# Values on the first loads, gate products inside the first softmax, the output product split and moved: a fused attention and FP4 feed-forward layer on 8 cores

**Trace summary.** The page is one execution under the profiler, slowest core; times in us unless marked ns, Lnnn a source line. Parts: engine busy times, 40 slices in busy tenths (PEclk is TensorE's granted clock), DMA queues, the critical chain, the costliest instruction groups (busy, mean ns, idle before and its releaser), DMA issues.

```text
span 91.9 us, 2147 instructions; the slowest of 8 cores (90.5 to 91.9 us)
## 1 busy us (share of the span) xinstructions
PE 85.3 (93%) x759; PEld 69.9 (76%) x759; DVE 60.4 (66%) x151; ACT 43.7 (48%) x158; POOL 36.2 (39%) x54
## 2 busy tenths in 40 slices
PE   5997699999999899999999989999999999999940
PEld 5996599896356454736477879999999999999930
DVE  0007727004997998889726887889987877775560
ACT  5000005032994798907140836755477657767300
POOL 5002300000003300669670237888988885530220
PEclk9999999999999999999999999999999999999998
DMA  2999999999989993000000000000000000000033
GB/s 39 303 220 243 297 291 360 348 314 360 297 267 304 322 247 98 0 4 7 0 4 4 0 0 7 4 0 0 0 0 7 4 0 0 0 7 0 0 91 105
DMA packets 4047, 10.46 MB, mean 114 GB/s; under 512 B 428, under 2 KB 832, under 8 KB 3904
## 3 DMA queue, kind: packets, MB, share of 16 engines
q1 hardware_dynamic: 3812, 10.06, 36.4%
q10 hardware_dynamic: 220, 0.20, 0.7%
HBM read 9.86 MB, written 0.41 MB: 112 GB/s over the span
## 4 chain that ended last, share of the span: by engine, by line
PE 80%; DMA 8%; SPq 3%; DVE 2%; issue 2%; DVEq 1%; POOL 1%
PE psum L1064 18%; PE psum L1047 15%; DMA ctx_wk_sb<-in_ctx_wk 8%; PE psum L926 8%; PE psum L883 8%; PE psum L932 8%; PE psum L846 6%; PE psum L835 3%; PE psum L898 3%; PE psum L1075 2%; PE psum L919 2%; PE psum L875 2%; SPq L274 2%; PE psum L1081 1%; PE psum L947 1%
## 5 line engine op out<-in xcount | busy, mean ns | idle before, releaser
L1064 PE MATMUL psum<-hidden,wdn 128*128 128x200 f32 (+1 forms) x104 | 18.1, 319 | 0.0
L1047 PE MATMUL psum<-mT_hi,codes_up 128*128 128x200 f16 (+1 forms) x104 | 16.4, 236 | 0.0
L1047 PE MATMUL psum<-mT_lo,codes_up 128*128 128x200 f16 (+1 forms) x104 | 16.4, 236 | 0.0
L1064 PEld LDWEIGHTS psum<-hidden,wdn 128*128 128x128 f32 x104 | 15.7, 191 | 0.2 <-DVE hidden L745 0.2
L345 POOL TENSOR_SCALAR rwide<-rinv,coef_a 100x512 f32<-100x512 f32 x2 | 3.2, 1606 | 25.8 <-DVE rinv L609 25.8
L336 POOL TENSOR_TENSOR wdn<-codes_down,scale_dn 128x512 f32<-128x512 fp8e4 x11 | 12.4, 1139 | 1.7 <-DVE codes_down L586 1.0
L737 DVE SCALAR_TENSOR_TENSOR part_gate<-psum,scale,part_gate 128x200 f32<-128x200 f32 (+1 forms) x26 | 9.0, 390 | 4.5 <-ACT part_gate L477 4.0
L394 ACT ACTIVATE probs<-psum,nmax 100x96 f32<-100x96 f32 x32 | 10.4, 369 | 3.3 <-DVE nmax L604 3.3
L477 ACT ACTIVATE part_gate<-psum,scale 128x200 f32<-128x200 f32 (+1 forms) x26 | 8.9, 394 | 3.4 <-PE psum L1047 3.4
L1047 PEld LDWEIGHTS psum<-mT_lo,codes_up 128*128 128x128 fp8e4 x104 | 9.9, 98 | 0.7
L1047 PEld LDWEIGHTS psum<-mT_hi,codes_up 128*128 128x128 fp8e4 x104 | 10.0, 98 | 0.6 <-issue 0.3
(11 more groups left out here) (94 smaller groups left out, 128.2 us busy)
## 6 DMA issues: line engine op xcount, KB each, us to landing
ctx_wk_sb<-in_ctx_wk SPq DMA_DIRECT2D x4, 352.0 KB, 7.6
scale_dn<-in_down_scales SPq DMA_DIRECT2D x1, 1408.0 KB, 22.2
wq_sb<-in_wq SPq DMA_DIRECT2D x2, 512.0 KB, 9.8
wv_sb<-in_wv SPq DMA_DIRECT2D x2, 512.0 KB, 11.0
wg_sb<-in_wg SPq DMA_DIRECT2D x1, 1024.0 KB, 17.2
wo_sb<-in_wo SPq DMA_DIRECT2D x1, 1024.0 KB, 18.1
codes_up<-in_up_words SPq DMA_DIRECT2D x1, 768.0 KB, 13.0
codes_down<-in_down_words SPq DMA_DIRECT2D x1, 704.0 KB, 18.3
```

Of the source, the lines that this page charges most:

```text
L1047: last = nc.tensor.matmul(product(step, i, k), code, mT[half][:, k, cols], start=half == HI, stop=half == LO)
L1064: last = nc.tensor.matmul(to, wdn[:, c, 128 * j:128 * j + 128], hidden[:, step % RING, cols], start=start and j % 2 == 0, stop=step in LAS ...
```

**Timings so far.**

| what | before |
|---|---|
| time, median of 3 (lowest to highest) | 94.07 us (93.65 to 94.29) |
| profiled execution, span from first to last instruction, slowest core | 91.9 us |
| spans of the 8 cores in that execution | 90.5 to 91.9 us |
| PE busy | 85.3 us (93%) |
| DVE, ACT, POOL busy | 60.4, 43.7, 36.2 us |
| granted TensorE clock, mean of the slowest core | 0.996 |
| first context and wk block in use (PE, L835) | 4.38 us |
| x in use (DVE, L524) / second normed x (DVE, L539) ready | 7.29 us / 10.84 us |
| warming matmuls inside the keys (PE, L819, 36 of them) | 6.40 us, for 2.17 us |
| wq, wv halves, 512 KB each, issue to landing (median) | 9.8 and 11.0 us |
| wq halves issued (SyncE, L265) | 4.58 us, for 1.39 us |
| turn of the normed x (PE, L813) | 0.69 us |
| attention of one batch (PE, L919) / turn of inverse (PE, L908) | 0.89 us / 0.35 us |
| first product of the feed-forward block (PE, L1047) | 49.96 us |

**Reference program.**

```python
xn = rmsnorm(layernorm(x)) * norm_w
q, k, v = xn @ wq.T, ctx @ wk.T, ctx @ wv.T          # 16 heads of 32
p = softmax(where(mask, q @ k.T * 32 ** -0.5, -inf)) # nan (nothing unmasked) becomes 0
attn = (p @ v) @ wo.T
x = x + tanh(g_xattn) * sigmoid(xn @ wg.T) * attn
m = layernorm(x)
gate, up = split(m @ dequant(gate_up).T)             # 2 x 1408
y = (silu(gate) * up) @ dequant(down).T
x = x + tanh(g_ffn) * y / sqrt(mean(y * y) + 1e-6)
```

**Patch.** Loads: the first four blocks pair the context with wv in place of wk; wk comes behind them in two halves, with x and the small inputs between these; the mask follows; the loads of up words and wg change places. PE computes the values of both batches from the first four blocks, then the keys, without the 36 warming matmuls; both gate products stand between the turns of the softmax of batch 0; the output product of batch 0 is cut in two and waits for `s_oT` and `s_g` between turns of batch 1; the turn of the second norm of batch 0 comes behind the output product of batch 1 in place of ahead of it. ACT copies the values, DVE decodes three jobs before the first row maximum, copies two of batch 1's turned probabilities and spreads the second inverse in place of POOL, and runs the first half of batch 1's residual before `tokens_lo`.

```diff
@@ -160,9 +160,9 @@
         bank = [psum[:, i, :] for i in range(8)]
 
         VALUES = (bank[6], bank[7])
-        TURNED = ((4, 5, 4, 5), (7, 0, 1, 2))
-        GATES = (bank[6], bank[4])
-        RT, ATTN, OUT = (bank[6], bank[3]), (bank[4], bank[7]), (bank[5], bank[0])
+        TURNED = ((4, 5, 4, 5), (0, 1, 2, 3))
+        GATES = (bank[6], bank[7])
+        RT, ATTN, OUT = (bank[4], bank[4]), (bank[5], bank[5]), bank[6]
         TURNED2 = bank[6]
 
         JOB, SCORES, TURNEDG, OT = bank[0], bank[2], bank[4], bank[1][:, 0:L]
...
@@ -265,16 +266,19 @@
                 sp.dma_start(W[name][:, blocks.start:blocks.stop, :], w[128 * blocks.start:128 * blocks.stop, :].rearrange("(k p) n -> p k n", p=128))\
                   .then_inc(loaded, 16)
 
-            sp.dma_start(ctx_wk_sb[:, 0, :], ctx_wk[:, 0, :]).then_inc(s_wk[0], 16)
+            def load_context_and_wv(k):
+                sp.dma_start(ctx_wv_sb[:, k, :], ctx_wv[:, k, :]).then_inc(s_wv[k], 16)
+
+            for k in range(KT):
+                load_context_and_wv(k)
+            load_rows("wk", wk, range(0, 2), s_wk[0])
             sp.dma_start(firsts[:, :], first).then_inc(s_first, 16)
-            sp.dma_start(ctx_wk_sb[:, 1, :], ctx_wk[:, 1, :]).then_inc(s_wk[1], 16)
+            load_rows("wk", wk, range(2, 4), s_wk[1])
 
             sp.wait_ge(s_mset, 1)
             for h in range(HPG):
                 sp.dma_start(maskall[HD * h:HD * h + 1, :, :].rearrange("p b m -> p (b m)"),
                              mask.rearrange("b m -> (b m)").unsqueeze(0)).then_inc(s_mask, 16)
-            sp.dma_start(ctx_wk_sb[:, 2, :], ctx_wk[:, 2, :]).then_inc(s_wk[2], 16)
-            sp.dma_start(ctx_wk_sb[:, 3, :], ctx_wk[:, 3, :]).then_inc(s_wk[3], 16)
             for half in range(2):
                 load_rows("wq", wq, range(2 * half, 2 * half + 2), s_wq[half])
 
@@ -286,11 +290,9 @@
                 cols = slice(WORDS_UP * first_tile, WORDS_UP * (first_tile + count))
                 sp.dma_start(codes_up[:, cols], up_words[:, cols]).then_inc(s_upw[p], 16)
 
-            for half in range(2):
-                load_rows("wv", wv, range(2 * half, 2 * half + 2), s_wv[half])
             load_up_words(0)
+            load_weight("wg", wg)
             load_up_words(1)
-            load_weight("wg", wg)
             sp.dma_start(codes_down[:, :], down_words).then_inc(s_dnw, 16)
             sp.dma_start(scale16[:, :], up_scales).then_inc(s_ups, 16)
             load_weight("wo", wo)
...
@@ -343,12 +345,11 @@
 
                 pool.wait_ge(s_rinv, b + 1)
                 nc.gpsimd.tensor_scalar(rwide[:, b, :, :, :], rinv[:, b, :, :].rearrange("t h g -> t g h").unsqueeze(3).broadcast_to([L, HG, HPG, HD]),
-                                        coef_a[0:L, b:b + 1], None, ALU.mult).then_inc(s_rc, 1)
+                                        coef_a[0:L, b:b + 1], None, ALU.mult).then_inc(s_rc[b], 1)
 
             with pool.If(heads_short(pool)):
                 pool.wait_ge(s_coef, 1)
                 spread_inverse(0)
-                spread_inverse(1)
             with pool.Else():
                 pool.wait_ge(s_coef, 1)
             pool.wait_ge(s_tanh, 1)
...
@@ -416,6 +417,9 @@
                 nc.scalar.activation(mT[HI][:, blocks, tokens(b)], turned[:, L * blocks.start:L * blocks.stop].rearrange("p (k t) -> p k t", t=L), ACT.Copy,
                                      scale=TOKEN_SCALE).then_inc(s_mthi, 1)
 
+            for b in range(B):
+                act.wait_ge(s_vp, b + 1)
+                nc.scalar.activation(values[:, b, :], VALUES[b][0:TAIL, :], ACT.Copy).then_inc(s_v[b], 1)
             act.wait_ge(s_first, 16)
             nc.scalar.activation(tanhs[:, :], gates, ACT.Tanh).then_inc(s_tanh, 1)
             for hg in range(HG):
...
@@ -428,19 +432,19 @@
             with act.If(heads_short(act)):
                 for h in range(HPG):
                     exp(0, h)
+                gate_tanh(0, GATES[0])
                 probs_T(0, 2)
+                probs_T(0, 3)
                 exp(1, 0)
-                probs_T(0, 3)
                 inverse_T(0)
                 exp(1, 1)
                 exp(1, 2)
                 exp(1, 3)
-                gate_tanh(0, GATES[0])
-                for h in range(HPG):
-                    probs_T(1, h)
+                gate_tanh(1, GATES[1])
+                probs_T(1, 2)
+                probs_T(1, 3)
                 inverse_T(1)
                 silu_table()
-                gate_tanh(1, GATES[1])
                 tokens_hi(0, TURNED2, slice(0, KT), 1)
             with act.Else():
                 act.wait_ge(f_pad, 3)
...
@@ -675,30 +682,41 @@
                 norm2_variance(0)
 
             with dve.If(heads_short(dve)):
+                decode(0)
+                decode(1)
+                attention_coefficients()
+                decode(2)
                 row_max(0, 0)
                 row_max(0, 1)
-                decode(0)
-                tail_values(0)
+                decode(3)
                 probs_T(0, 0)
                 probs_T(0, 1)
-                decode(1)
+                decode_shift(4)
                 inverse(0)
+                decode_magnitudes(4)
                 row_max(1, 0)
                 row_max(1, 1)
-                tail_values(1)
-                decode(2)
+                decode_signs(4)
+                decode(5)
                 attn_norm(0)
-                decode(3)
-                decode(4)
+                probs_T(1, 0)
+                probs_T(1, 1)
+                decode(6)
                 inverse(1)
-                decode(5)
-                decode(6)
+                spread_inverse(1)
                 up_scales_cast()
-                norm2_first(OUT[0])
+                gated(0, OUT, 0)
+                residual(0, 0)
                 attn_norm(1)
+                norm2_moments(0, 0)
+                norm2_variance(0)
                 norm2(0, 0)
+                gated(1, OUT_HALVES[0], 1)
+                residual(1, 1)
+                norm2_moments(1, 1)
                 tokens_lo(0, TURNED2, slice(0, KT), 1)
             with dve.Else():
+                attention_coefficients()
 
                 nc.vector.memset(full_ctx[:, :, M:MP], 0.0).then_inc(f_pad, 1)
                 nc.vector.memset(full_values[:, :, :, HD:VW], 1.0).then_inc(f_pad, 1)
...
@@ -765,10 +786,9 @@
                 nc.vector.scalar_tensor_tensor(yout[:, b, cols], Y[b][0:L, cols], rrms[:, b:b + 1], x1[:, b, cols], ALU.mult, ALU.add).then_inc(s_yo, 1)
 
             dve.wait_ge(s_unit, 1)
-            for part_no in (1, 2):
-                gated(1, OUT_HALVES[part_no - 1], part_no)
-                residual(1, part_no)
-                norm2_moments(1, part_no)
+            gated(1, OUT_HALVES[1], 2)
+            residual(1, 2)
+            norm2_moments(1, 2)
             norm2_variance(1)
             less_mean(1, 1)
             less_mean(1, 2)
@@ -824,13 +844,21 @@
                     pe.wait_ge(s_xn, b + 1)
                     turn_tokens(b, xn, bank[4 + b]).then_inc(s_xt, 1)
 
+            def tail_values():
+                for k in range(KT):
+                    pe.wait_ge(s_wv[k], 16)
+                    for b in range(B):
+                        last = nc.tensor.matmul(VALUES[b][0:TAIL, :], ctxT[:, k, TAIL * b:TAIL * b + TAIL], W["wv"][:, k, :],
+                                                start=k == 0, stop=k == KT - 1)
+                        if k == KT - 1:
+                            last.then_inc(s_vp, 1)
+
             def keys():
                 for k in range(KT):
-                    if k == 1:
-                        keep_warm(WARM_KEYS, bank[7])
-                    if k == KT - 1:
+                    if k % 2 == 0:
+                        pe.wait_ge(s_wk[k // 2], 16)
+                    if k == 3:
                         first_tokens()
-                    pe.wait_ge(s_wk[k], 16)
                     for hg in range(HG):
                         last = nc.tensor.matmul(bank[hg][:, 0:TK], W["wk"][:, k, 128 * hg:128 * hg + 128], ctxT[:, k, :],
                                                 start=k == 0, stop=k == KT - 1)
@@ -839,6 +867,9 @@
 
             def queries():
                 pe.wait_ge(s_xT, B)
+
+                for b in range(B):
+                    pe.wait_ge(s_v[b], 1)
                 for k in range(KT):
                     if k % 2 == 0:
                         pe.wait_ge(s_wq[k // 2], 16)
...
 
                     pe.wait_ge(s_pTd, h - 1)
-                if b == 1 and h == 0:
-
-                    pe.wait_ge(s_v[1], 1)
                 to = bank[TURNED[b][h]]
                 for hg in range(HG):
...
+                pe.wait_ge(s_rc[b], 1)
                 if b == 0:
 
-                    pe.wait_ge(s_v[0], 1)
+                    pe.wait_ge(s_pT, 1)
                 for hg in range(HG):
```

(100 more changed lines are left out.)

**Estimate beforehand.** TensorE was taken to bound the kernel, waiting for loads before 11.5 us and hardly at all from there to 50 us. Terms -2.3 + 1.1 + 1.7 + 1.5 gave +2.0 us, taken as +1.5: 95.6 us, range 93.2 to 97.2.

**After the run.** Slower: a run takes 15.5% more time than it did.

The changed kernel took 108.53 us (median of 6, 108.0 to 108.93) against 94.03 us (6 runs, 93.24 to 94.29): 1.155 times the time of before, 95% interval 1.1475 to 1.1625. It is 14.5 us slower; 95.6 us were forecast.

The account below looks back on a forecast made before the run.

Parts of the forecast that it names:

- the sum: Whole kernel: -2.3 + 1.1 + 1.7 + 1.5 = +2.0 us against the kernel before.
- Early part: First loads to queries: queries 4.9 us later with 7.2 us of values already done, so 2.3 us gained.
- The wait ahead of the first output product: Middle part, batch 0: TensorE has 3.8 us of work against VectorE's near 4.8 us, so it waits 1.1 us.
- The second inverse and normalisation: Middle part, batch 1: behind decode, spread, gating and residual on VectorE, they add about 1.7 us.
- The end of the stage: Second norm's turn to first feed-forward product: turn, copies and hand-overs stand bare, 1.9 us, so 1.5 us lost.
- The discount: Whole kernel: some waits should overlap, so +1.5 us was taken instead of +2.0 us.
- The direction: Whole kernel: slower by over 1%, chance 0.58; within 1%, 0.25; faster by over 1%, 0.17.

Follow-up runs that it names:

- the early part alone: Kernel before with only the new load order, both batches' values first in place of the warming matmuls, and ScalarE copying them: 103.91 us, ratio 1.099.

**Why the prediction was wrong.**

The main cause of the measured 14.5 us is TensorE's granted clock, not the order of the work. In the six measured executions two to eight cores stood at 0.81 (in the one that was traced, from 12.8 us on). In a batch where no core stood so, the same changed kernel took 100.2 us beside 94.67 us. So of the 14.5 us about 9 are 0.81 (14.5 less 5.5; in a third batch the changed kernel took 107.02 us at the median of five executions with such cores and 97.79 us in the one without), 3.1 are a fall to one half in the middle part (100.2 us, and 97.14 us with small matmuls in TensorE's four waits), and the rest, 2.5 us, is the schedule, that is, the new order of the work. The split joins several batches, so it is an estimate.

- **The step that failed** is one that the sum made in silence: that each matmul costs behind the move what it cost ahead of it. That the values "cost about 1 us more there, because the first matmuls run slowly" priced only the first microseconds. The move puts 16 matmuls of 512 columns, 7.4 to 8.4 us without a break, on all cores at once; inside or at the end of that stretch, at 11 to 13 us, the clock fell to 0.81 on pairs of cores. In one batch cores stood at 0.81 in 5 of 6 runs of the changed kernel, and in 0 of 5 with 12 small matmuls on ones ahead of each of three blocks. So on that chip breaking the stretch with light work removes the fall; why it does is not shown. The stretch alone does not decide it: on another chip no core of the changed kernel stood at 0.81 for its length in 6 runs, while the kernel before, which has no such stretch, had a pair at a mean of 0.84 in two of eleven, and the cores beside a fallen pair ran the same stretch and kept their clock. With zeros as the moving operand two of four runs still had such cores, with pauses one of four, with the early part alone one of six. What makes one chip, core or execution prone to it stays open. The Trainium skill, "TensorE: Matmul & The Clock Gate", Part 1, tells of a peak-current limiter that takes a whole die to 13/16 of the clock once three of its cores run dense matmuls; the level agrees (0.81), but both traces that caught it show two cores of a die at it and the other two at means of 0.965 to 0.99, and the measurement decides.
- **Early part: right.** With the values moved ahead of the keys, the forecast was: queries 4.9 us later, 7.2 us of values done, 2.3 us gained. On core 2, which kept its clock: 4.6 us later (13.69 to 18.32 us), 2.6 us gained.
- **The wait ahead of the first output product: right in kind, a quarter too large.** TensorE was to wait there for VectorE's normalisation of batch 0, 1.1 us; it did, for 0.84 us.
- **The second inverse and normalisation: right in kind, too small.** The forecast was 1.7 us of waits for batch 1's inverse and normalisation on VectorE; measured were 1.11 and 1.44 us, 0.85 us more. In both kernels GpSimd starts scaling weights when VectorE's last decode of down words is done. Before, the cast of the scales stood right behind that decode and was over when GpSimd began; now the reciprocal and the spread that VectorE took over stand between, the cast falls beside GpSimd's work, ahead of the normalisation that TensorE waits for, and takes 1.10 us in place of 0.20.
- **The end of the stage: right.** The turn of the second norm, put behind the output product, was to leave its copies bare: forecast 1.9 us from the turn's start to the first feed-forward product, measured 1.7 us (49.61 to 51.33 us on core 2). That batch 1's first layer-norm chain would be held up as much does not show: TensorE waits 0.2 us for its result, before 0.4 us.
- **The discount was wrong.** The terms gave +2.0 us and +1.5 was taken, "some of the waits should overlap". None did: four waits of 4.6 us in all, the first feed-forward product 2.6 us later, core 2's last matmul 2.4 us later (89.5 us, before 87.1), and with the waits filled the kernel is 2.5 us slower by the batch's medians (97.14 against 94.67).
- **The waits were priced as waits only.** They were forecast one by one, and TensorE's idle time in them was taken for free beyond their length. On core 0 it was busy 0.56 us of the 2 us ahead of 48, and ran the second output product at 1.2 GHz, in 5.38 us where core 2 took 3.70. The kernel before hardly waits there, so its rows showed no such price.
- The direction held, but the kernel was slower mostly for a reason that the forecast did not have. The range, 93.2 to 97.2 us, would just have held the schedule's price; it had no room for the clock.

**What to carry to other kernels.**

Before adding durations, ask what the move does to TensorE's granted clock: where it makes waits of a microsecond or more in a row, and where it joins dense stages that loads or light work kept apart. Matmuls that look like mere waiting may be holding the clock up in a gap or breaking up a dense stretch: removing 36 of them was counted as a gain here (no run put those 36 back alone; small matmuls between the values and in the waits gave time back). And read the clock core by core: the slowest core's page alone would have put 14 us on the new order of the work, of which a core with its clock intact shows 3.

**What the runs showed of the hardware.**

- A third level of the granted clock, 0.81, on pairs of cores (6 and 7, or 2 and 3) while the other two of the same die kept means of 0.965 to 0.99. In the two executions that were traced with it, it came at 11.0 and 12.8 us and stayed to the end, apart from some 3 us at one half on the pair of one of them. It is not this change's alone: two of eleven executions of the kernel before had a pair at a mean of 0.84 in one batch. One pair is enough: in one batch an execution with a single pair at it took 107.02 us, and one without took 97.79 us.
- Work added to a waiting engine shortened the kernel: 76 small matmuls in TensorE's four waits took it from 100.2 us to 97.14 us.
- Behind waits of 1.1 and 1.44 us the clock fell to one half on three of six cores and not on the other three, in one execution of one program.
- VectorE's cast of 88 columns took 200 ns in the kernel before and 1,097 ns in the changed one, where GpSimd scaled weights at the same time. Core 2, timelines of GpSimd and of VectorE, the kernel before, then the changed one:

```profile
40.28 2.62 POOL L336 TENSOR_TENSOR wdn<-codes_down,scale_dn 128x512 f32<-128x512 fp8e4 x2 [1.00 <-DVE codes_down L586]
```

```profile
40.11 0.20 DVE L596 TENSOR_SCALAR scale<-scale 128x88 f32<-128x88 f16 x1
```

```profile
41.81 2.34 POOL L338 TENSOR_TENSOR wdn<-codes_down,scale_dn 128x512 f32<-128x512 fp8e4 x2 [5.58 <-DVE codes_down L592]
```

```profile
43.12 1.10 DVE L602 TENSOR_SCALAR scale<-scale 128x88 f32<-128x88 f16 x1
```

In the changed kernel the two end together, near 44.2 us. The Trainium skill, "SBUF — State Buffer", "Who interferes with whom", says that a VectorE instruction in a two-port mode and GpSimd block each other for a whole instruction. The trace agrees in its times: the cast, recorded from 43.12 us on, stood beside GpSimd's second instruction (42.87 to 44.15 us), ended 0.07 us behind it and took 0.9 us longer than before. Which mode the cast ran in, no row shows.
